# Two transformer layers with experts: the second attention's norm taken batch by batch, its two turns written out, one pass of its features moved to ScalarE

### What is the reference?

```python
x = x + gb * _L0_ffn_ref(h, ...)                    # experts of layer 0
h = _layernorm(x, axis=-1) * (1 + ca) + sa
x = x + ga * _L1_attn_ref(h, ...)

# _L1_attn_ref: 16 heads of 8
qkv = x @ Wqkv.T + bqkv
q = (jax.nn.elu(q) + 1.0 + FEAT_EPS) / jnp.sqrt(E)
k = jax.nn.elu(k) + 1.0 + FEAT_EPS
kv_cumsum = jnp.cumsum(jnp.einsum('blhe,blhf->blhef', k, v), axis=1)
k_cumsum = jnp.cumsum(k, axis=1)
num = jnp.einsum('blhe,blhef->blhf', q, kv_cumsum)
den = jnp.einsum('blhe,blhe->blh', q, k_cumsum)[..., None] + FEAT_EPS
out = num / den
```

### Which lines change?

Four things change. The norm ahead of the second attention is done within `combine`, batch by batch: aggregation, square root, reciprocal and scaling of four tiles; TensorE turns that batch and makes its values, and VectorE stores the values of a batch after the norm of the next. The loop of two turns is written out on every engine, and the order of the steps is one list for both turns: the second turn's projections stand in TensorE's order right behind the last output products of the first, and the clearing of the state ahead of the last division. The negative part of the features, formerly a VectorE pass and an exponential, is two ScalarE passes: relu(-y), then exp(-that). The copy of a turn's values is gone; the products read them where they lie.

```diff
+    for _s in STEPS:
+        PE1 += [(_k, f"out{_s}")] + ([(_k, f"sum{_s}")] if _s // 2 < CT - 1 else [])
+        PE1 += [(_k, f"a{_s + 1}")] if _s + 1 in STEPS else ahead(_k, QK)
+        PE1 += [(_k, f"t{_s}")]
...
+            def batch_norm(c):
+                four = slice(CT * c, CT * c + CT)
+                stats_of(x_tok, c)
+                dve.wait_ge(ln_stats, B + c + 1)
+                for i in range(CT * c, CT * c + CT):
+                    ins = dve.bn_aggr(mean_var[:, i, :], stats[:, i, :])
+                ins.then_inc(b_mv, 1)
+                dve.wait_ge(b_std, c + 1)
+                link(dve.reciprocal(rstd[:, four], std[:, four]))
+                for i in range(CT * c, CT * c + CT):
+                    ins = dve.tensor_scalar(x_norm[:, i, :], x_tok[:, i, :], mean_var[:, i, 0:1], rstd[:, i:i + 1],
+                                            ALU.subtract, ALU.mult)
+                ins.then_inc(ln_norm, 1)
+
+            def keep_values(c):
+                dve.wait_ge(v_proj, c + 1)
+                for i in range(CT):
+                    ins = dve.tensor_tensor(v_one[:, CT * c + i, :, 0:DK], W[4 + c][:, P * i:P * i + P].rearrange("p (h d) -> p h d", h=H),
+                                            brow[:, 1, :].rearrange("p (h d) -> p h d", h=H), ALU.add)
+                if c == B - 1:
+                    ins.then_inc(v_done, 1)
...
                     if n == 0:
                         dve.wait_ge(x_added, c + 1)
-                        stats_of(x_tok, c)
+                        batch_norm(c)
+                        if c:
+                            keep_values(c - 1)
...
+            dve.memset(v_one[:, :, :, DK:VW], 1.0)
             combine(0)
-            norm(2, x_tok, True)
-            dve.memset(v_one[:, :, :, DK:VW], 1.0)
-            for c in range(B):
-                dve.wait_ge(v_proj, c + 1)
...
-            with dve.Fori(0, B // 2) as k:
+            keep_values(B - 1)
+            for k in HALVES:
...
-                done(dve.tensor_scalar(v_cur.rearrange("p u c h f -> p (u c h f)"),
-                                       v_one[:, cut(2 * CT * k, 2 * CT)].rearrange(two), 1.0, None, ALU.mult))
-                done(dve.memset(state, 0.0))
-                for i, w in enumerate(QK):
-                    pe(w)
-                    j = R_BQKV + i % 2
-                    done(dve.tensor_scalar(feat[:, i, :], W[i], vec[:, j:j + 1], 0.0, ALU.add, ALU.min))
...
+                if k + 1 in HALVES:
+                    half_begins(k + 1)
                 normalize(STEPS[-1])
...
-            deviation(2)
-            turned(2, lambda c: h_all[:, c, :], *modded(1, 1, 0))
-            with act.Fori(0, B // 2) as k:
+            for c in range(B):
+                four = slice(CT * c, CT * c + CT)
+                act.wait_ge(b_mv, c + 1)
+                act.activation(std[:, four], mean_var[:, four, 1], ACT.Sqrt, bias=eps).then_inc(b_std, 1)
+                act.wait_ge(ln_turn, 2 * B + c + 1)
+                act.activation(h_all[:, c, :], W[c], ACT.Identity, scale=modx[:, 1, 1, c:c + 1], bias=modx[:, 1, 0, c:c + 1]).then_inc(ln_h, 1)
+            for k in HALVES:
...
-                    act.wait_ge(v1, nth(DVE1, f"min{w}", k))
-                    done(act.activation(feat[:, i, :], feat[:, i, :], ACT.Exp))
+                    act.wait_ge(p1, nth(PE1, w, k))
+                    done(act.activation(feat[:, i, :], W[i], ACT.Relu, scale=-1.0, bias=bqk_less[:, i % 2:i % 2 + 1]))
+                    act.wait_ge(a1, nth(ACT1, f"below{w}", k))
+                    done(act.activation(feat[:, i, :], feat[:, i, :], ACT.Exp, scale=-1.0))
...
-            turn_norm(2)
-            values_of(1)
-            pe.wait_ge(v_done, 1)
-            with pe.Fori(0, B // 2) as k:
+            for c in range(B):
+                pe.wait_ge(ln_norm, c + 1)
+                turn4(W[c], lambda i: x_norm[:, CT * c + i, :], ln_turn)
+                pe.wait_ge(ln_h, 2 * B + c + 1)
+                for i in range(CT):
+                    ins = pe.matmul(W[4 + c][:, P * i:P * i + P], h_all[:, c, P * i:P * i + P], wT[:, 6, :], start=True, stop=True)
+                ins.then_inc(v_proj, 1)
+            for k in HALVES:
...
+                    if k == 0 and s == 0:
+                        pe.wait_ge(v_done, 1)
...
                     if s + 1 in STEPS:
                         weights(s + 1)
+                    elif k + 1 in HALVES:
+                        projections(k + 1)
                     ac(f"out{s}")
                     turn4(out_t, lambda n: out_sb[:, u, P * n:P * n + P], p1)
-                dv(f"at{STEPS[-1]}")
+            pe.wait_ge(v1, nth(DVE1, f"at{STEPS[-1]}", HALVES[-1]))
```

More of the change, by code:

```diff
@@ L94, with in_turn, ahead @@
 STEPS = range(2 * CT)
[L95 to L102, removed]
+HALVES = range(B // 2)
+def in_turn(steps):
+    return [(k, e) for k in HALVES for e in steps(k)]
+def ahead(k, names):
+    return [(k + 1, e) for e in names] if k + 1 in HALVES else []
+PE1 = [(0, w) for w in QK]
+DVE1 = [(0, "zero")]
+for _k in HALVES:
+    PE1 += [(_k, e) for e in ("turn0", "turn1", "a0")]
+    DVE1 += [(_k, f"{e}{w}") for w in QK for e in ("max", "fin")]
+    for _s in STEPS:
+        PE1 += [(_k, f"out{_s}")] + ([(_k, f"sum{_s}")] if _s // 2 < CT - 1 else [])
+        PE1 += [(_k, f"a{_s + 1}")] if _s + 1 in STEPS else ahead(_k, QK)
+        PE1 += [(_k, f"t{_s}")]
+        DVE1 += [(_k, f"m{n}_{_s}") for n in range(3)] + ([(_k, f"{e}{_s - 1}") for e in ("den", "rden", "at")] if _s else [])
+        DVE1 += [(_k, f"state{_s}")] if _s // 2 < CT - 1 else []
+    DVE1 += ahead(_k, ["zero"]) + [(_k, f"{e}{STEPS[-1]}") for e in ("den", "rden", "at")]
+ACT1 = in_turn(lambda k: [f"{e}{w}" for w in QK for e in ("below", "exp")] + ["ktok0", "ktok1"] + [e for s in STEPS for e in (f"raw{s}", f"out{s}")])
+POOL1 = in_turn(lambda k: ["q0", "q1"] + [e for s in STEPS for e in [f"m{s}"] + ([f"q{s + 2}"] if s + 2 in STEPS else [])])
 CST = {}
@@ L112, in nth @@
 def nth(steps, name, turn=0):
-    return turn * len(steps) + steps.index(name) + 1
+    return steps.index((turn, name)) + 1
 def cut(i, n=1):
@@ L205, in adaln_kernel @@
         bqk1 = sb("bqk1", [P, 2])
+        bqk_less = sb("bqk_less", [P, 2])
         den = sb("den", [P, 2, H])
@@ L250, in adaln_kernel @@
         v_one = later[:, 0:n_one].rearrange("p (c h f) -> p c h f", c=NT, f=VW)
-        v_cur = later[:, n_one:n_one + 2 * CT * H * VW].rearrange("p (u c h f) -> p u c h f", u=2, c=CT, f=VW)
-        state = later[:, n_one + 2 * CT * H * VW:n_one + 2 * CT * H * VW + 2 * H * 32].rearrange("p (u h f) -> p u h f", u=2, f=32)
+        state = later[:, n_one:n_one + 2 * H * 32].rearrange("p (u h f) -> p u h f", u=2, f=32)
         q_bd = big[:, 0:2 * H4 * P].rearrange("p (u h l) -> p u h l", u=2, h=H4)
@@ L297, in adaln_kernel @@
         ln_mv, ln_std, ln_norm, ln_turn, ln_h = sem("mean_var_ready"), sem("std_ready"), sem("norm_ready"), sem("norm_turned"), sem("h_ready")
+        b_mv, b_std = sem("batch_mean_var_ready"), sem("batch_std_ready")
         v_proj, v_done = sem("values_projected"), sem("values_ready")
@@ L342, in lanes_of_prep, with norm_turn @@
             return 0 if i < HQ else 1 + (i - NPREP) // HQ
+        def norm_turn(m):
+            return m if m < 2 else m - 1
         def uses(ring, n, j):
@@ L502, in _ @@
             exchange(0)
-            with pool.Fori(0, B // 2) as k:
+            for k in HALVES:
                 def blocks(s):
@@ L547, in norm_stats @@
                 ins.then_inc(ln_mv, 1)
-                dve.wait_ge(ln_mv, m)
+                dve.wait_ge(ln_mv, norm_turn(m))
             def norm_apply(m, src):
-                dve.wait_ge(ln_std, m)
+                dve.wait_ge(ln_std, norm_turn(m))
                 link(dve.reciprocal(rstd[:, :], std[:, :]))
@@ L591, in _ @@
             dve.tensor_scalar(bqk1[:, :], vec[:, R_BQKV:R_BQKV + 2], 1.0, None, ALU.add)
+            dve.tensor_scalar(bqk_less[:, :], vec[:, R_BQKV:R_BQKV + 2], -1.0, None, ALU.mult)
             first_stats(1)
@@ L943, in pe, with half_begins @@
                     dve.wait_ge(p1, nth(PE1, name, k))
-                two = "p c h f -> p (c h f)"
-                done(dve.tensor_scalar(v_cur.rearrange("p u c h f -> p (u c h f)"),
-                                       v_one[:, cut(2 * CT * k, 2 * CT)].rearrange(two), 1.0, None, ALU.mult))
-                done(dve.memset(state, 0.0))
-                for i, w in enumerate(QK):
-                    pe(w)
-                    j = R_BQKV + i % 2
-                    done(dve.tensor_scalar(feat[:, i, :], W[i], vec[:, j:j + 1], 0.0, ALU.add, ALU.min))
+                def half_begins(k):
+                    dve.wait_ge(p1, nth(PE1, QK[0], k))
+                    done(dve.memset(state, 0.0))
+                if k == 0:
+                    half_begins(0)
                 for i, w in enumerate(QK):
@@ L1018, in deviation @@
             def deviation(m):
```

(14 more changed lines are left out.)

### What does the profiler show before the change?

How to read it: one execution, slowest core, us unless ns; L and a number is a source line. 1 busy time by engine, 2 the same in 40 slices (tenths; PEclk the granted TensorE clock), 3 DMA queues, 4 the chain that set the end, 5 groups by cost and what they waited for, 6 DMA issues and landing times.

```text
span 885.0 us, 22213 instructions
## 1 busy us (share of the span) xinstructions
PE 714.8 (81%) x8869; PEld 508.1 (57%) x8869; DVE 543.1 (61%) x1273; ACT 401.2 (45%) x951; POOL 281.2 (32%) x260
## 2 busy tenths in 40 slices
PE   4789999999999999999999852781379696517992
PEld 2356666666666666666666641661246365517992
DVE  5646666657666676666766587233566666762554
ACT  3736666656656555666566321341222322203441
POOL 0033333333333333333332000745225251005741
PEclk9989999999999999999999975896589899657996
DMA  8300003000030100303000220781000003108753
GB/s 317 99 7 2 1 3 97 11 18 1 3 96 2 26 2 3 97 2 91 2 3 2 89 104 5 192 140 48 16 1 2 0 0 120 48 14 269 239 156 107
DMA packets 35582, 53.94 MB, mean 61 GB/s; under 512 B 8304, under 2 KB 26736, under 8 KB 35104
## 3 DMA queue, kind: packets, MB, share of 16 engines
q1 hardware_dynamic: 27824, 43.99, 16.5%
q0 software_dynamic: 2912, 5.97, 3.3%
q10 hardware_dynamic: 4752, 2.64, 1.0%
HBM read 36.60 MB, written 7.60 MB: 50 GB/s over the span
## 4 chain that ended last, share of the span: by engine, by line
PE 69%; DVE 14%; DMA 5%; POOL 5%; issue 4%; ACT 2%; SPq 1%; DVEq 0%; ACTq 0%; POOLq 0%
PE banks L1193 16%; PE banks L1252 13%; PE banks L1259 7%; PE banks L1307 6%; PE banks L1288 6%; POOL rel_v L476 3%; PE banks L1414 3%; PE banks L1411 2%; PE banks L1424 2%; PE banks L1483 2%; PE banks L1513 2%; PE banks L1504 2%; PE banks L1226 2%; DMA rel_v<-tokens,tok_of 2%; POOL x_norm L499 2%
## 5 line engine op out<-in xcount | busy, mean ns | idle before, releaser
L656 DVE TENSOR_REDUCE neg_max<-banks 128x1 f32<-128x512 f32 x256 | 175.5, 686 | 151.8 <-PE banks L1259 151.5
L1060 ACT ACTIVATE probs<-banks,neg_max 128x512 f32<-128x512 f32 x256 | 176.1, 688 | 168.8 <-DVE neg_max L656 168.8
L454 POOL TENSOR_TENSOR qst<-q,cst_h 128x512 f16<-128x512 f16 x64 | 66.5, 1039 | 284.1 <-PE banks L1259 279.7
L1193 PE MATMUL banks<-cst,probs 128*128 128x128 f32 x1024 | 137.4, 273 | 6.2 <-DVE ring L651 3.3
L1252 PE MATMUL banks<-rel_k,q2st 128*128 128x512 f16 x512 | 133.6, 384 | 8.4 <-POOL q2st L458 8.4
L1193 PEld LDWEIGHTS banks<-cst,probs 128*128 128x128 f32 x1024 | 119.3, 141 | 36.0 <-issue 9.6
L458 POOL TENSOR_TENSOR q2st<-q,cst_h 128x512 f16<-128x512 f16 x64 | 87.8, 1372 | 18.8 <-DMA q<-q 18.8
L476 POOL DMA_INDIRECT rel_v<-tokens,tok_of x52 | 49.7, 956 | 136.5 <-DVE tok_of L857 62.4
L651 DVE COPY ring<-banks 128x512 f32<-128x512 f32 x128 | 87.1, 681 | 1.9 <-PE banks L1193 1.8
L1067 ACT COPY ring<-banks 128x512 f32<-128x512 f32 x128 | 74.2, 580 | 12.4 <-PE banks L1193 12.4
L1259 PE MATMUL banks<-k,qst 128*32 128x512 f16 x1024 | 78.8, 385 | 0.0
(11 more groups left out here) (200 smaller groups left out, 982.2 us busy)
## 6 DMA issues: line engine op xcount, KB each, us to landing
ring<-in_experts_dram SPq DMA_DIRECT2D x23, 516.0 KB
q<-q SPq DMA_DIRECT2D x32, 256.0 KB
ring<-in_experts_dram SPq DMA_DIRECT2D x29, 129.0 KB
rel_v<-in_rel_v_dram SPq DMA_DIRECT2D x1, 3584.0 KB, 16.1
tokens<-x_norm SPq DMA_DIRECT2D x8, 256.0 KB, 2.3
rel_v<-in_w_dram SPq DMA_DIRECT2D x1, 2048.0 KB, 7.6
results_by_expert<-k ACTq DMA_DIRECT2D x29, 64.0 KB, 4.2
ring<-in_w_dram SPq DMA_DIRECT2D x1, 1792.0 KB, 6.8
```

The lines of the kernel that those rows point to most:

```text
L656: dve.tensor_reduce(neg_max[:, n % 4:n % 4 + 1], scores_bank(n), AX.X, ALU.max, negate=True).then_inc(max_ready, 1)
L1060: act.activation(probs[:, n % 4, :], scores_bank(n), ACT.Exp, bias=neg_max[:, n % 4:n % 4 + 1], accum_out=row_sum[:, b, g:g + 1]).then_inc ...
L1193: ins = pe.transpose(dst[:, P * c:P * c + P], src(c), ident[:, :])
```

### How long did it take before?

| what | us |
|---|---|
| time, median of 3 runs | 886.02 (882.87 to 887.28) |
| time of the profiled execution | 886.8 |
| span of its profile | 885.0 |
| TensorE busy with matmuls | 714.8 (81%) |
| VectorE busy | 543.1 (61%) |
| ScalarE busy | 401.2 (45%) |
| GpSimd busy | 281.2 (32%) |

### What was predicted before the run?

It took two stretches to be bound by short passes of other engines while TensorE mostly waits, TensorE itself being the limit inside the attention's steps. 886.0 - 8.8 - 4.8 gave 872.4 us, range 866.5 to 878.5.

### Faster or slower?

Change in run time: -1.4%.

The kernel took 872.48 us (median of 4 runs, 871.41 to 873.77) against 886.6 us (882.87 to 887.28) for the kernel before: a ratio of 0.9863, interval 0.9838 to 0.9887. Timed once more on another chip it took 875.66 us (874.32 to 875.74) against 884.37 us (881.52 to 889.2): 0.9891, interval 0.9841 to 0.9941. The change is faster by 9 to 14 us.

A forecast was written before the change was run, and what follows sets the result against it.

The forecast's parts named there:

- The first stretch: From landing of the last gathered rows to the second attention's first score products: 28.5 us would become 19.7, 8.8 saved.
- late for the last batch: Norm ahead of the second attention: VectorE, about 5.8 us per batch landing 5.2 us apart, starts the last 1.2 us late.
- up to the scaling: Last batch's norm: combining, statistics, square root and reciprocal take 3.9 us instead of 4.7, with four aggregations instead of sixteen.
- the scaling with its handover: Last batch's norm: its scaling takes a quarter of 4.19 us, so 1.05 us.
- turning and copy: Behind the last batch's scaling: one turning and copy take 1.9 us.
- ScalarE's passes with the table load: Features before the first scores: two ScalarE passes for each of four, about 5.9 us, plus a 1.28 us table load.
- the end: Ahead of the second attention's first scores: maximum, addition and the last turning add 2.3 us.
- the last batch's values: Ahead of the second attention: the last batch's value products take a quarter of 5.08 us, so 1.3 us.
- the first projection: Ahead of the second attention's features: the first projection takes 0.9 us.
- The table load on the path: Features ahead of the second attention: the 1.28 us table load, hidden before, comes between ScalarE's first two passes.
- The feared other end: Features: relu and exponential share no ScalarE table, eight pairs load two each, 20 us more: 893 us; slower had chance 0.05.
- Between the turns: From first turn's last output products to second turn's first scores: 13.3 us would become 8.5, 4.8 saved.

### Why was the prediction right in its time and wrong in one step?

The forecast was 872.4 us, made up of 8.8 us saved between the last gathered rows and the second attention's first score products, and 4.8 us saved between its two turns. The kernel took 872.48 us, and 875.66 us on another chip. The first saving came as forecast, the second was half of what was forecast, and the sum met the first median by luck, through time saved in places for which the forecast had nothing.

**The main cause of the gain is the norm taken batch by batch, so that three batches' norm, turning and values run while the rows of the next are still gathered.** From the landing of the last rows to the first scores it is 19.7 us, and 20.6 in a second profile, where it was 28.5. With the norm alone put back in one piece this stretch was 26.2 us again and the kernel took 881.4 us, 0.9976 of the kernel before (0.9956 to 0.9995) where the whole change is at 0.9863 and 0.9891. The other parts are needed too: the norm by batches alone gave no gain in time that can be told from none (last point).

- **The first stretch: right, with errors that cancelled, which is luck.** The forecast was 19.7 us, the measurement 19.8. VectorE was late for the last batch by 0.7 us (forecast 1.2); up to the scaling 3.8 us (3.9), the scaling with its handover 1.2 (1.05), turning and copy 2.0 (1.9), ScalarE's passes with the table load 6.3 (7.2), and the end 2.0 (2.3). Two terms were too small: the last batch's values took 2.07 us (1.3) and the first projection 1.74 (0.9). For the values a quarter of 5.08 us had been taken, but that row of the chain of waits before held 24 of the 32 records only, as the chain left it for VectorE's store; all 32 took 5.96 us, a quarter of which is 1.5. And both prices were those of the kernel before, where TensorE had just been busy for 9.99 us of 11.0; now its work came in bursts, 12.72 us busy of 21.0, and the granted clock was 0.50 from 613 to 634 us and 0.65 on average during the four projections.
- **The table load on the path: right.** The forecast put ScalarE's load of its function table between the first two passes of the features, and there it stands: 1.28 us between the first pass (relu) and the exponential, where it had been hidden; with VectorE's pass put back it was hidden again, behind the values. The feared other end, two loads for each of eight pairs of passes and 20 us more, did not come: one load serves all eight pairs, and in the seven behind the first, relu and exponential follow each other with no load between them. The load began 0.02 us behind the pass ahead of it and the exponential 0.01 us behind the load.
- **Between the turns: the step that failed.** The forecast said that behind the first turn's last products remain "the copy of 0.59, 5.9 of ScalarE's passes and 2.0 of tail", 8.5 us. It took 10.8. The projections were said to run beside the copy, the turning and the division; but the last turning stood behind all four projections in TensorE's order (3.63 us), and ran right behind them. The division waited for that turning, and VectorE's eight feature passes stood behind the division in VectorE's order. So the stretch is 3.6 us of projections, 0.5 of turning, 0.8 of division, 4.8 of VectorE's passes and 1.1 of the turning ahead of the scores, and ScalarE was done 3.5 us before VectorE. With the turning put ahead of the projections, the stretch fell from 10.75 to 9.72 us although the projections started 1.3 us later, which shows that the order and not ScalarE's passes set it.
- **What the forecast did not have.** In the first pair of profiles 4.2 us are saved in other places: 2.6 ahead of the first gather, 0.7 within the turns' steps and 0.9 behind the attention. They stand where the second stretch fell 2.3 us short. In a second pair, on one chip, these places together give only 0.9 us, and there the gain in the median was 8.7 us, not 13.6. One of them repeats: a stall of 1.56 us of TensorE in the middle of layer 0's attention, in code that the change leaves alone, stood in all five profiles of kernels with the loop of two turns and in none of the five where the turns are written out. These lose 0.36 to 0.65 us at a later place instead. Both losses come behind a late transfer of instructions (476 to 479 and 418 to 430 of TensorE's instructions behind the one before, where the average is 258), from which the author estimates that TensorE waited for its own code; no run tested that, and transfers 420 and 417 instructions behind, near 495 us, had no such stop.
- **The parts do not add up.** The norm by batches alone, in the kernel before, shortened the first stretch by 4.5 to 5.5 us, yet its time was 0.9990 of the kernel before (0.9970 to 1.0011). There the projections still waited for the last values' store and lost the clock that they had before (5.5 and 6.5 us at 0.67 and 0.56 instead of 3.7 at 1.00), and the sixteen turnings behind the attention ran at a lower clock in both of its profiles (3.3 and 3.1 us at 0.56 and 0.60 instead of 2.0 at 1.00). In the whole change the projections no longer wait for that store, and as ScalarE starts behind the first projection, the chain of waits holds only that one at the slow clock (1.72 us, at 0.50), not four. Part of the missing gain stays unexplained: the three profiles of the kernel before lie about 3 us above its medians on two of the chips. Why the turnings fall to the lower clock was not tried, and neither were the written-out turns without the other parts.

### What carries over to other kernels?

Work that stands behind the last of a row of gathers is worth cutting into the gathers' pieces, and its price is that of the last piece alone; but price that piece at the clock that TensorE will have when its work comes in short bursts (0.56 to 0.67 for the projections here), not at the one it had behind one run (1.00). And look at what follows: here the batches alone shortened their stretch by 4.5 to 5.5 us and left the time where it was. When a later stage's first products are pulled ahead in an engine's order, look at what now stands behind them: a short product on which another engine's whole queue hangs (here a turning of 0.5 us) belongs ahead of a long one (3.6 us). Here that took 1.0 us off the stretch, too little to show in the time. And time shifted here in stages that the change does not touch (2.6 us ahead of the first gather in the first pair of profiles), so compare the traces stage by stage before a gain is credited to a part.

### What did the runs show of the hardware?

- The clock given back. The same eight records of projections took 3.69 us at a granted clock of 1.00 behind a run of matmuls that was 9.99 us busy of 11.0, and 5.5 to 6.5 us at 0.67 and 0.56 behind 21 us in which TensorE was busy in bursts, at 0.50. So the 4.5 to 5.5 us gained in that stretch came with a lower clock of TensorE right behind the bursts.
- TensorE stopped for 1.56 us between two matmuls that waited for nothing that the profile shows, at the same matmul in each of five profiles, and not there in five others whose program differed some 400 us later; those lose 0.36 to 0.65 us near 370 us instead. The stop begins 0.02 to 0.07 us behind the end of a transfer of 16 KB of instructions, and the group of matmuls with the small loss begins 0.5 to 0.8 us behind such an end, after 476 to 479 and 418 to 430 of TensorE's instructions since the end of the transfer before, where the average is 258. Near 495 us transfers that came 420 instructions behind in the kernel before and 417 after the change had no such stop. So the profile names no releaser, but its DMA records give a place to look. That the stop is code that came late is the author's estimate from these times and counts, not tested.
